# Linear attention stage: k projected ahead of q, one q_quad copy set per tile, v_own spread over the chunks

**Trace summary.** One profiled execution on the slowest core, in us unless ns is written; L12 is line 12 of the kernel. 1 busy time (PEld: TensorE's weight loads), 2 busy tenths in 40 slices (PEclk: granted clock), 3 DMA queues, 4 the chain that ended last, 5 costly groups with the idle time before them and its releaser, 6 DMA issues.

```text
span 615.7 us, 11059 instructions
## 1 busy us (share of the span) xinstructions
PE 518.0 (84%) x3276; PEld 392.2 (64%) x3276; DVE 429.4 (70%) x1144; ACT 362.6 (59%) x846; POOL 297.7 (48%) x414
## 2 busy tenths in 40 slices
PE   3998897979889793458998998998998989989992
PEld 2576675657657572336676776776766767768771
DVE  2576767677776764436867976887779778778771
ACT  2774656657465741345585675665755856766652
POOL 6315223141523322421766666656756765657562
PEclk9999999999999996568999998999999998999995
DMA  6400000000000000000000000000000000000001
GB/s 171 99 3 19 8 12 19 1 19 2 18 2 2 2 2 2 0 1 1 1 1 1 2 18 1 1 19 2 1 17 2 1 18 1 18 1 2 17 2 35
DMA packets 15057, 8.27 MB, mean 13 GB/s; under 512 B 1587, under 2 KB 14998, under 8 KB 14998
## 3 DMA queue, kind: packets, MB, share of 16 engines
q1 hardware_dynamic: 14998, 7.56, 4.6%
HBM read 5.46 MB, written 2.10 MB: 12 GB/s over the span
## 4 chain that ended last, share of the span: by engine, by line
PE 39%; DVE 21%; ACT 15%; issue 13%; POOL 8%; SPq 1%; DMA 1%; DVEq 1%; POOLq 0%; ACTq 0%
PE bank L1377 10%; PE bank L1317 6%; PE bank L1319 5%; PE bank L1318 5%; PE bank L1313 4%; PE bank L1407 4%; ACT v_own L452 3%; ACT q_quad L466 3%; POOL rstd L829 3%; POOL hid_lo L870 3%; DVE stats L1108 2%; ACT hid_hi L621 2%; ACT x L533 2%; PE bank L1426 2%; DVE gu L1255 2%
## 5 line engine op out<-in xcount | busy, mean ns | idle before, releaser
L870 POOL TENSOR_TENSOR hid_lo<-hid,hid_hi 128x512 fp32r<-128x512 f32 (+1 forms) x112 | 145.7, 1304 | 101.0 <-ACT hid_hi L621 96.6
L1377 PE MATMUL bank<-q_quad,k_heads 128*128 128x512 f32 (+3 forms) x256 | 92.4, 453 | 10.7 <-DVE k_heads L941 10.7
L1317 PE MATMUL bank<-x3T_hi,w_hi 128*128 128x512 f32 (+1 forms) x224 | 94.9, 424 | 0.6 <-DVE hid L1259 0.3
L1319 PE MATMUL bank<-x3T_hi,w_lo 128*128 128x512 f32 (+1 forms) x224 | 90.0, 402 | 0.0
L1318 PE MATMUL bank<-x3T_lo,w_hi 128*128 128x512 f32 (+1 forms) x224 | 89.7, 400 | 0.0
L963 DVE TENSOR_TENSOR scores<-bank,causal 128x512 f32<-128x512 f32 (+3 forms) x128 | 60.9, 486 | 38.2 <-PE bank L1377 36.2
L1255 DVE TENSOR_TENSOR gu<-bank,w_bc 128x512 f32<-128x512 f32 x88 | 60.5, 687 | 24.9 <-PE bank L1319 23.3
L1259 DVE TENSOR_TENSOR hid<-gu,bank 128x512 f32<-128x512 f32 x88 | 60.5, 688 | 21.5 <-ACT bank L610 18.9
L621 ACT ACTIVATE hid_hi<-hid 128x512 fp32r<-128x512 f32 (+1 forms) x112 | 69.6, 622 | 5.6 <-DVE hid L1263 4.6
L610 ACT ACTIVATE bank<-bank 128x512 f32<-128x512 f32 x88 | 51.5, 585 | 36.4 <-PE bank L1319 36.3
L1377 PEld LDWEIGHTS bank<-q_quad,k_heads 128*128 128x128 f32 x256 | 40.2, 194 | 23.4 <-DVE k_heads L941 11.3
(11 more groups left out here) (184 smaller groups left out, 1038.4 us busy)
## 6 DMA issues: line engine op xcount, KB each, us to landing
x_cur<-in_L_attn_x_dram SPq DMA_DIRECT2D x8, 256.0 KB, 2.8
out_dram<-x SPq DMA_DIRECT2D x8, 256.0 KB, 2.2
w_ff<-in_L_ffn_W_dram SPq DMA_DIRECT2D x2, 704.0 KB, 5.9
w_ff<-in_L_ffn_W_dram SPq DMA_DIRECT2D x8, 88.0 KB, 5.3
w_ff<-in_L_ffn_Ws_dram SPq DMA_DIRECT2D x2, 176.0 KB, 6.2
w_nat<-in_L_attn_W_dram SPq DMA_DIRECT2D x1, 256.0 KB, 3.3
w_raw<-in_L_ffn_weight_int_dram SPq DMA_DIRECT2D x1, 128.0 KB, 4.2
w_ff<-in_L_ffn_Ws_dram SPq DMA_DIRECT2D x1, 128.0 KB, 4.9
```

Source lines behind the costliest of these rows:

```text
L870: nc.gpsimd.tensor_tensor(hid_lo[b][0:m], hid[b][0:m], hid_hi[b][0:m].bitcast(F32), ALU.subtract)\
L1317: nc.tensor.matmul(o, w1, x_hi, start=first, stop=False)
L1319: return nc.tensor.matmul(o, w0, x_hi, start=False, stop=last)
L1377: nc.tensor.matmul(ps_scores[b][:, 0:QUADS * (CHUNK - 32 * b)], k_heads[p][:, 4 * n + b, :, :].rearrange("p r j -> p (r j)"), q_quad[n % 2 ...
```

**Timings so far.**

- time, median of 3 runs: 617.47 us (616.92 to 617.94)
- time of the profiled execution: 617.67 us
- its span: 615.7 us
- PE busy: 518.0 us (84%)
- VectorE (DVE) busy: 429.4 us (70%)
- ScalarE (ACT) busy: 362.6 us (59%)
- GpSimd (POOL) busy: 297.7 us (48%)
- `q_quad` copies (L466): 128 of 32x128, 39.2 us, mean 306 ns
- `v_own` copies (L452): 128 of 32x128, 40.5 us, mean 317 ns
- share of the chain that ended last: PE 39%, DVE 21%, ACT 15%, issue 13%, POOL 8%

**Computes.**

```python
def attention(x, Wq, Wk, Wv, Wo, bo):            # x (2, 2048, 128), per head d = 8
    q = elu(x @ Wq.T) + 1
    k = elu(x @ Wk.T) + 1
    v = x @ Wv.T
    S, z = 0, 0                                  # per batch row and head
    for chunk of 128 tokens:
        A = tril(q @ k.T)
        num = A @ v + q @ S
        den = A.sum(-1) + q @ z + 1e-5
        out = num / den
        S, z = S + k.T @ v, z + k.sum(tokens)
    return out @ Wo.T + bo

x = layernorm(x + attention(x))
x = layernorm(x + int8_ffn(x))
x = layernorm(x + scan_with_layernormed_cell(x))
x = layernorm(x + top2_of_8_experts(x) + shared_expert(x))
```

**Modification.** k is projected in chunk 1 and q in chunk 2; VectorE and GpSimd make `kT` and `k_heads` one chunk earlier, `qT` one chunk later. `q_quad` holds a whole tile in two buffers, and is written in 4 copies of 32x512 at the end of ScalarE's work for chunk 2, after the new `qT`. `v_own` gets one block of four copies in each chunk, where it had none, two, one and one. The GpSimd clears of `q_quad` at the start grow with it.

```diff
-        q_quad = [sb1(f"q_quad{n}", [P, QUADS, CHUNK]) for n in range(2)]
+        q_quad = [sb1(f"q_quad{p}", [P, QUADS, TILE]) for p in range(2)]
...
-            def quads_apart(c, n, p, t):
-
-                if n == 0:
-                    act.wait_ge(s["q_ready"], t + 1)
-                if isinstance(c, int) and c < 2:
+            def quads_apart(t, p):
+                act.wait_ge(s["q_ready"], t + 1)
+                if t == 0:
                     act.wait_ge(s["quad_zero"], 2)
                 else:
-                    act.wait_ge(s["score_ps"], 4 * (c - 1))
+                    act.wait_ge(s["score_ps"], 4 * SUB * (t - 1))
                 for g in range(QUADS):
                     rows32 = slice(32 * g, 32 * g + 32)
-                    nc.scalar.activation(q_quad[n % 2][rows32, g, :], qT[p][rows32, CHUNK * n:CHUNK * (n + 1)],
-                                         ACT.Copy).then_inc(s["qquad_ready"], 1)
+                    nc.scalar.activation(q_quad[p][rows32, g, :], qT[p][rows32, :], ACT.Copy).then_inc(s["qquad_ready"], 1)
...
                     if not last:
                         front(t + 1, 1 - p, n)
-                    if n < SUB - 2:
-                        quads_apart(c + 2, n + 2, p, t)
-                    elif not last:
-                        quads_apart(c + 2, n + 2 - SUB, 1 - p, t + 1)
                     if not last:
-                        for b in ((), (0, 1), (2,), (3,))[n]:
-                            own_values(t + 1, 1 - p, b)
+                        own_values(t + 1, 1 - p, n)
+                        if n == 2:
+                            quads_apart(t + 1, 1 - p)
                     if n == 1 and not (isinstance(t, int) and t == 0):
                         attn_norm(t - 1, 1 - p)
...
             for part in range(SUB):
                 front(0, 0, part)
-                if part == 1:
-                    quads_apart(0, 0, 0, 0)
-                    quads_apart(1, 1, 0, 0)
+                if part == 3:
+                    quads_apart(0, 0)
...
                     if not last and n == 1:
-                        front_q(t + 1, 1 - p)
-                    if not last and n == 2:
                         front_k(t + 1, 1 - p)
                         front_heads(t + 1, 1 - p)
+                    if not last and n == 2:
+                        front_q(t + 1, 1 - p)
...
             def k_transposed(t, p):
-                pe.wait_ge(s["k_ready"], t + 1)
+                pe.wait_ge(s["q_ready"], t + 1)
...
-                if b == 0:
-                    pe.wait_ge(s["qquad_ready"], 4 * (c + 1))
+                    pe.wait_ge(s["qquad_ready"], 4 * (t + 1))
...
-                                 q_quad[n % 2][:, :, 32 * b:CHUNK], start=True, stop=True).then_inc(s["score_ps"], 1)
+                                 q_quad[p][:, :, CHUNK * n + 32 * b:CHUNK * (n + 1)], start=True, stop=True).then_inc(s["score_ps"], 1)
...
                     if not last and n == 1:
+                        project_k(t + 1)
+                    if not last and n == 2:
                         project_q(t + 1)
-                    if not last and n == 2:
-                        project_k(t + 1)
```

**Estimate beforehand.** No engine alone was taken to bound a 27.2 us first-stage tile; PE waits in turn for ScalarE copies and k_heads. 0.9 + 0.4 - 0.7 = 0.6 us, up to 0.9, times seven: 4 to 6 us, so 612.2 us, range 607.5 to 616.5.

**After the run.** New time over old: 1.0127, so slower.

| | before | after |
|---|---|---|
| median of 4 runs | 617.19 us | 624.98 us |
| range | 616.72 to 617.94 | 621.94 to 628.75 |
| ratio, 95% interval | | 1.0127 [1.0079, 1.0175] |
| profiled execution | 617.67 us, span 615.7 us | 628.75 us, span 626.8 us |

The change costs 1.3%, where 0.9% less was forecast. The runs of after spread over 6.8 us, those of before over 1.2 us. The profiled execution is the longest of the four.

The account below looks back on a forecast made before the run.

Parts of the forecast that it names:

- The wait for v_own: Before a tile's first attend, PE's 0.90 us stand behind four q_quad copies was to go whole.
- The wait for attnT after chunk 1: After chunk 1, PE's 1.36 us stand was to shrink, with VectorE's 1.32 us of k_heads added: about 0.4 us gained.
- First score later by 0.7 us: Before the next tile's first score, qT then four 32x512 copies, 2.4 us, replace kT then k_heads, 1.71 us.
- Sum per tile: Each first-stage tile-to-tile step: 0.9 + 0.4 - 0.7 = 0.6 us saved, up to 0.9 us if v_own copies stay hidden.
- the second term: PE's stand for attnT after chunk 1: about 0.4 us gained per tile-to-tile step.
- the third: The chain before the next tile's first score: 0.7 us longer per tile-to-tile step.
- The saving taken seven times: The 0.6 to 0.9 us per step was counted for seven tile-to-tile steps: 4 to 6 us.
- The start taken as even: At the start of the kernel, the change was to cost or save nothing.
- The way to be slower that it named: VectorE's k_heads delay chunk 2 by 1.32 us, q_quad copies hold numT: 0.7 us lost per step, 622.5 us; slower 0.13.

**Why the prediction was wrong.**

It forecast 612.2 us; the kernel takes 624.98 us. The main cause is TensorE's clock. The change puts qT and four 32x512 copies of q_quad directly ahead of the first score of each tile, PE stands idle there for 2.79 us, and behind five of the seven such waits of the profiled execution the granted clock is at the lower level, 1.2 GHz, for some microseconds. In that execution, whose span grew by 11.1 us, the falls cost 8.7 us: 6.0 us in the four slow steps between tiles, against steps at full clock, and 2.7 us in the last tile, against the kernel with that wait filled. Filled so, by ten matmuls of constants ahead of the score and with nothing else altered, the kernel took 618.17 us: 6.8 of the 7.8 us lost are gone, and the clock behind all seven waits is full. Some of the 6.8 us can be the start and not the clock: in the two profiled executions, 11.3 us apart, 2.5 us of the difference lie ahead of the first added matmul and 8.6 us between the first score of tile 1 and the next stage. With the wait cut to 1.50 us instead, by copying the first chunk's columns first, the clock held too and the kernel took 614.10 us.

The Trainium skill's page "TensorE: Matmul & The Clock Gate" (Part 1, What's actually happening) says that the clock has two states, 1.2 and 2.4 GHz, and that the PE's recent activity decides between them. The trace agrees: the same two score matmuls took 1.10 us at full clock and 2.05 us at half of it.

Point by point:

- **The wait for v_own (v laid out for the attend), 0.9 us saved per tile: right.** The wait of 0.90 us ahead of a tile's first attend is gone from the trace of the changed kernel.
- **The wait for attnT after chunk 1, 0.4 us saved: too small.** The wait of 1.36 us became one of 0.57 us for VectorE's normalising, behind its 1.32 us of k_heads. 0.79 us were saved.
- **First score later by 0.7 us: too small, and the step that failed.** The wait went from 1.53 to 2.79 us, 1.26 us more. The copies were sized nearly right, 2.58 us for the four against 2.4. What was missed is that qT ends 0.07 us before PE's last attend does, where kT ended 0.48 us before it. Worse, the forecast took the wait as lost time and nothing else. That the matmuls after a longer stand of PE run at half the clock was not in the sum, and that is the 8.7 us.
- **Sum per tile, about 0.6 us saved: right as long as the clock holds.** The three measured terms give 0.90 + 0.79 - 1.26 = 0.43 us, and the steps between tiles at full clock went from 27.20 to 26.67 us, 0.53 us. That this comes near 0.6 us is luck in part: the second term was 0.4 us too small, the third 0.6 us. Where the clock fell the steps took 28.04 to 28.28 us. In the profiled execution four such steps cost 6.04 us over the full-clock step, and the last tile took 2.69 us more than in the kernel with the wait filled (27.15 and 24.46 us from its first score to the next stage).
- **The saving taken seven times: wrong for the first tile.** In the kernel before, the first tile has no wait for attnT after chunk 1 that could shrink. With the change PE waits 0.57 us there and 2.80 us in place of 1.53 us ahead of the next first score: 1.84 of the 2.09 us that the first tile got longer, at full clock.
- **The start taken as even: wrong.** The first tile's score now waits for q_quad behind the transposed k (1.43 us), and in the profiled execution kT, now projected first, let the next projection start at 18.05 us where qT had let it start at 15.63. VectorE's cast of the int8 weights, which comes ahead of kT, took 4.99 us there, until GpSimd's longer clears were through. In the kernel before, those longer clears alone cost 0.7 us. How often the changed kernel's cast is caught so was not settled: with the wait filled that projection started at 15.83 us, with the wait cut short at 17.95 us.
- **The way to be slower that it named, k_heads on VectorE delaying chunk 2 by their full 1.32 us while the q_quad copies hold numT back: not the one.** The wait behind k_heads is 0.57 us; the saving was larger than forecast. The copies did hold numT back, to 164.14 us where the attend ended at 161.57, but PE stood for the same copies itself.

What stays after the clock is put right is 1.0 us over the kernel before, with an interval of the ratio, 0.9999 to 1.0025, that just takes in no difference at all. In the profiles of the kernel with the wait filled and of the kernel before, the later start (28.44 against 26.74 us) and the first tile (22.66 against 20.27 us) cost 4.1 us, and the steps and the last tile give back 4.8 us; the medians put the balance on the other side by 1.0 us, which these few profiles do not resolve.

**What to carry to other kernels.**

When several short waits of PE are merged into one long one, the sum of idle time is not what decides: read the granted clock behind the longest wait, since there the matmuls that follow can take nearly twice as long. Merging four small copies into one saves busy time (39.2 to 20.0 us here) but makes the first consumer wait for the last column; let the consumer's part be copied first. Compare the mean granted clock of the runs too: here all four runs of the changed kernel (0.933 to 0.942) lie below all twenty of the kernel before (0.948 to 0.959). The spread of the times is a weaker sign: 6.8 us over four runs, but the kernel before spread 2.4 us over twenty and the one with the wait filled 3.3 us over ten.

**What the runs showed that was not expected.**

- The same wait of 2.79 us, in the same code, let the clock fall five times and left it up twice in one execution. Waits of about 1.5 us left it up all fourteen times, seven in the kernel before and seven with the first chunk's columns copied first; the one wait of 2.38 us, at the start of the latter kernel, let it fall. The Trainium skill's page "TensorE: Matmul & The Clock Gate" (Part 1, What's actually happening) says that the watch on PE's activity runs freely and does not start anew with a kernel. That would let equal waits end differently; no run here shows what decided it.
- At the start the granted clock reads 1.00 in every kernel, though the matmuls there are slow: in the changed kernel two products of 128x512 that follow each other start 0.42 us apart at 18.65 and 19.07 us, and 0.23 us apart at 40.55 and 40.78 us. So the clock of a stretch is better read with the spacing of its matmuls beside it.
- A VectorE cast that met GpSimd's clears, three of them one after the other, took 4.99 us, past the ends of two of them; where it got in between two clears it took 1.18 us. The Trainium skill's page "SBUF — State Buffer" (Who interferes with whom) says that VectorE's casts, where their operands allow a mode with two ports, can contend with GpSimd for a shared pair of ports that one of them holds for a whole instruction. The trace agrees in that the cast ended with the clears, 0.08 us after the last; that the ports are the reason is not shown by a run here.
- VectorE's minimum over 128x512 took 0.63 us beside GpSimd's w_lo in the changed kernel, where the same operation took 0.42 us a chunk earlier, with GpSimd idle; the cause was not tested.
